# Other orders for the steps of the encoder and the fusion attention

**Profiler page.** One profiled execution on the slowest core, in us unless ns is written; L12 is line 12 of the kernel. 1 busy time (PEld: TensorE's weight loads), 2 busy tenths in 40 slices (PEclk: granted clock), 3 DMA queues, 4 the chain that ended last, 5 costly groups with the idle time before them and its releaser, 6 DMA issues. The chain is left out here.

```text
span 3908.6 us, 56736 instructions
## 1 busy us (share of the span) xinstructions
PE 3559.9 (91%) x21536; PEld 2463.3 (63%) x21536; DVE 2427.1 (62%) x4986; ACT 2121.4 (54%) x3283; POOL 1129.7 (29%) x1040
## 2 busy tenths in 40 slices
PE   4799999999999999999999749999999999939998
PEld 3355555555555555555555447887887887739998
DVE  6566666666666666666665266767767767735443
ACT  0545555454555554545454338778778778714333
POOL 5223232333233322323232231111221221133444
PEclk7899999999999999999999869999999999979999
DMA  7333332333242424332331721111121111116663
GB/s 178 98 102 97 106 104 89 110 95 115 78 116 83 129 66 122 87 114 85 118 91 54 243 72 36 34 45 33 44 51 27 48 47 35 36 55 176 172 171 96
DMA packets 240128, 357.28 MB, mean 91 GB/s; under 512 B 43584, under 2 KB 138080, under 8 KB 235760
## 3 DMA queue, kind: packets, MB, share of 16 engines
q1 hardware_dynamic: 215856, 289.50, 25.5%
q0 software_dynamic: 23232, 63.36, 6.0%
q10 hardware_dynamic: 768, 0.79, 0.1%
HBM read 230.97 MB, written 107.36 MB: 87 GB/s over the span
## 5 line engine op out<-in xcount | busy, mean ns | idle before, releaser
L641 DVE TENSOR_REDUCE mx<-ring 128x2 f32<-128x1024 f32 x768 | 920.5, 1222 | 473.5 <-PE ring L406 467.9
L534 ACT ACTIVATE probs<-ring 128x1024 f32<-128x1024 f32 x768 | 767.6, 1024 | 443.1 <-PE ring L419 435.6
L1765 DVE CUSTOM_DVE_ANT_0 a_ring<-a_ring,a_masks 128x561 f32<-128x561 f32 (+1 forms) x480 | 351.8, 755 | 189.8 <-PE a_ring L1415 187.0
L406 PE MATMUL ring<-k_stack,q_stack 48*128 48x512 f32 x1536 | 374.6, 492 | 70.8 <-DVE mx L641 38.0
L419 PE MATMUL ring<-q_stack,k_stack 64*128 64x512 f32 x1536 | 359.0, 485 | 53.1 <-DVE mx L641 39.7
L1470 ACT ACTIVATE a_ring<-a_ring,a_nmx 128x561 f32<-128x561 f32 (+1 forms) x480 | 334.0, 696 | 133.5 <-DVE a_nmx L1765 128.9
L433 PE MATMUL acc<-probs,vals 128*32 128x512 f32 x3072 | 377.3, 609 | 0.7 <-ACT probs L534 0.7
L1295 POOL TENSOR_SCALAR_AFFINE_SELECT a_probs<-a_probs 128x256 f32<-128x256 f32 (+1 forms) x240 | 95.9, 399 | 919.5 <-ACT a_probs L1508 919.5
L406 PEld LDWEIGHTS ring<-k_stack,q_stack 48*128 48x128 f32 x1536 | 149.7, 195 | 292.4 <-DVE mx L641 94.5
L1508 ACT ACTIVATE a_probs<-a_ring 128x561 f32<-128x561 f32 (+1 forms) x480 | 274.2, 636 | 95.9 <-PE a_ring L1415 93.8
L419 PEld LDWEIGHTS ring<-q_stack,k_stack 64*128 64x128 f32 x1536 | 145.5, 193 | 275.7 <-issue 84.6
(11 more groups left out here) (250 smaller groups left out, 7104.2 us busy)
## 6 DMA issues: line engine op xcount, KB each, us to landing
q_stack<-qk_scratch SPq DMA_DIRECT2D x576, 64.0 KB, 2.4
k_stack<-qk_scratch SPq DMA_DIRECT2D x576, 64.0 KB, 2.4
qk_scratch<-qk_hi SPq DMA_DIRECT2D x32, 768.0 KB, 3.6
qk_scratch<-qk_lo SPq DMA_DIRECT2D x32, 768.0 KB, 5.2
a_q_hm<-a_q_hl SPq DMA_DIRECT2D x48, 280.5 KB
a_k_hh<-a_k_hh SPq DMA_DIRECT2D x48, 280.5 KB
tokens<-h_out SPq DMA_DIRECT2D x33, 384.0 KB, 2.5
h_in<-tokens SPq DMA_DIRECT2D x32, 384.0 KB, 4.1
```

The source lines that it names most:

```text
L406: last = nc.tensor.matmul(buf[:, r, :], q_st[s][terms, t, P * i:P * i + P], k_st[s][terms, t, :], start=True, stop=True)
L534: nc.scalar.activation(probs[n % 2][:, pair:pair + 2, x // 2, :], buf[:, :, :], ACT.Exp, scale=DK ** -0.5).then_inc(act, 1)
L641: nc.vector.tensor_reduce(mx[s][:, i, :].rearrange("p (r t) -> p r t", r=2)[:, :, t], buf[:, :, :], AX, ALU.max).then_inc(dve, 1)
L1765: nc.vector.tensor_tensor_reduce(own, own, masks[0:r, 4 * P - P * i:4 * P - P * i + N], -1.0, LARGEST, ALU.add, ALU.min, nmx[0:r, i, h:h + ...
```

**Starting point.**

| | before |
|---|---|
| time, median of 3 runs | 3890.39 us (3888.38 to 3899.74) |
| profiled execution: time / span | 3910.37 us / 3908.6 us |
| TensorE busy | 3559.9 us (91%) |
| VectorE busy | 2427.1 us (62%) |
| ScalarE busy | 2121.4 us (54%) |
| GpSimd busy | 1129.7 us (29%) |

**Task.**

```python
def layer(h, p):                                   # encoder, 4 times
    q = heads(h @ wq + bq_)
    k = heads(h @ wk + bk_)
    v = heads(h @ wv + bv_)
    scores = jnp.einsum('bhqd,bhkd->bhqk', q, k) / jnp.sqrt(jnp.float32(dk))
    attn = jax.nn.softmax(scores, axis=-1)
    o = jnp.einsum('bhqk,bhkd->bhqd', attn, v)
    ...
    h = _ln(h + o @ wo + bo_, g1_, bn1_)
    ff = jax.nn.relu(h @ w1 + b1_) @ w2 + b2_
    h = _ln(h + ff, g2_, bn2_)
...
dots = jnp.einsum('bhid,bhjd->bhij', q, k) * scale[None, :, None, None]   # fusion attention
dots = jnp.where(diag[None, None], MASK_VAL, dots)
attn = jax.nn.softmax(dots, axis=-1)
out = jnp.einsum('bhij,bhjd->bhid', attn, v)
```

**Patch.** Both strings are replaced by others with the same letters, equally often. No other line changes; numbers of buffers and semaphore values are worked out from the strings.

```diff
-ORDER = "jeehemehememhmepemhemheepheejmeppmememefmepmmfefmjmpjemmfmffefmepemfemfmmpmfmfjjfp"
+ORDER = "hhmjhmeemeemhmehejeehpemepmpejefeepmefmefmfmefmfmefmmpepmjfmmfeefmmfeepmefjmmpmjpm"
...
-A_ORDER = "qqvqqvwmeswmmsswmswmrsvqvvmermsmsrrsprreeeeeeemesmrrpsemmrsmpsmsprsmresmmmsrrspspeerermemlsprssqqqpxrrpeemresmmrrpsseerleeeememsspeperremrsmsmrpmrrsspreeerermmrmsspemsrsmqrsqrpremesrmrmmsmprsrsmrrrspsrqqsprrqqxppeeeemsmmsprrmsmssmprserepreermrmsmrrpsmrsprseeeerrrreeeememrprssreemmsmsprrrsrperreeepemmssmpsmmpsrrrrpprrpsrsrpxrr"
+A_ORDER = "qqqqvwmmsswemmsswmsmsvqmswemmrssvmvsvemmssmrpsermesmrrsrpreereeeerrrememsmmsmprsrsrrseeerrsqqqpxppeemsmmspsemmmrrrsrprsseerreeemrsmmppsmsemsrpsreeereeprlmrsmmplpssreemsmeprrsrremmmsprsrmsqqprrrrpsrsqqqqxprpereeereemmrrmrpssmsrspeeerreemremrrrrsprprrsreeemsmmrpmsmssmpsrsrrreeemmmrrrrprssrspeeermermmsspereepemmrmpssrsrsppppprrrx"
```

More of the change, by code:

```diff
@@ L982, in head_slot @@
     return 2 * slot_of(batch, h // 2) + h % 2
-A_ORDER = "qqvqqvwmeswmmsswmswmrsvqvvmermsmsrrsprreeeeeeemesmrrpsemmrsmpsmsprsmresmmmsrrspspeerermemlsprssqqqpxrrpeemresmmrrpsseerleeeememsspeperremrsmsmrpmrrsspreeerermmrmsspemsrsmqrsqrpremesrmrmmsmprsrsmrrrspsrqqsprrqqxppeeeemsmmsprrmsmssmprserepreermrmsmrrpsmrsprseeeerrrreeeememrprssreemmsmsprrrsrperreeepemmssmpsmmpsrrrrpprrpsrsrpxrr"
+A_ORDER = "qqqqvwmmsswemmsswmsmsvqmswemmrssvmvsvemmssmrpsermesmrrsrpreereeeerrrememsmmsmprsrsrrseeerrsqqqpxppeemsmmspsemmmrrrsrprsseerreeemrsmmppsmsemsrpsreeereeprlmrsmmplpssreemsmeprrsrremmmsprsrmsqqprrrrpsrsqqqqxprpereeereemmrrmrpssmsrspeeerreemremrrrrsprprrsreeemsmmrpmsmssmpsrsrrreeemmmrrrrprssrspeeermermsspereepemmrmpssrsrsppppprrrx"
 ROUTE = ([("r", x) for x in ("stats", "rsqrt", "norm")] + [("r", "gate", i, h) for i, _ in TILES for h in range(4)]
```

**Outcome.** New time over old: 1.0176, so slower.

| | before | after |
|---|---|---|
| median | 3889.39 us (4 runs, 3883.82 to 3899.74) | 3956.61 us (4 runs, 3953.49 to 3964.68) |
| ratio | | 1.0176, 95% interval 1.0149 to 1.0204 |
| span of the profiled execution | 3908.6 us | 3957.1 us |
| mean granted clock of TensorE | 0.948 | 0.915 |

What follows compares the result with a forecast made beforehand. TensorE was taken to bound both changed stages. From 3890 us, the attention gives 7, encoder switches cost 6 and less encoder idle time gives 12: 3877 us, range 3840 to 3908.

Steps and rivals of the forecast that it cites:

- What can pay there is idle time: Encoder: TensorE idles 23 of 400 us, about 120 us over 2,050 us; a tenth of it goes, gaining 12 us.
- The run of seven, and transposes close behind their evictions: Encoder: seven score products against three buffers, and transposes soon after evictions they need, cost 1 us per half turn: 3915 us.
- 7 us from the attention: Fusion attention: three joined runs of value products per batch, 0.3 us each, over 8 batches, gain 7 us.
- 6 us for one more run of score products: Encoder: score runs go from 24 to 25 per half turn; 0.2 us each over 32 half turns loses 6 us.

**Why the prediction was wrong.**

The prediction was 3877 us, range 3840 to 3908, most likely faster; measured were 3956.6 us, 67 us slower.

**The main cause.** In each half turn of the encoder the row maxima are transposed on TensorE, copied by ScalarE and sent by a transfer into a row of the stacked queries, and the first exponential product waits until they have landed. The old order had 5.95 us of other products between the transpose and that product, and no wait. The new order puts the transpose last in the half turn and the first exponential after six short steps. TensorE then waited 23 times in 1,600 us, 56.5 us in all (71.1 us over the whole encoder), where it had not waited there in any of the steady turns before, and its granted clock over this stretch fell from 0.97 to 0.90. With the orders left as changed and only this wait taken away (the row maxima sent elsewhere, so without the softmax's shift) the kernel took 3843.3 us, 113 us less and faster than before. With the first exponentials moved a few steps later, and everything computed, it took 3895.9 us, 61 us less (54 by the ratios to the kernel before).

The wait is the cause that the runs show; how it costs is in two parts. Taken away, it gave back 52.9 us of TensorE's idle time and 59.8 us of its busy time, for the same products. With the exponentials moved, the idle time even rose by 11.0 us, and the busy time fell by 73.5. So much of the price is the clock. But the wait is not all that brings the clock down: without it the clock still fell at 17 boundaries between 300 and 1900 us, for 174 us at 1.2 GHz in all, against 321 us with the wait and 103 us in the kernel before.

**"What can pay there is idle time."** The prediction counted idle time and the cost of switches, and it let a tenth of the idle time go, 12 us in the encoder. Over the encoder it fell by 12.6 us, as forecast. That agreement is in part luck: in 1,600 us the 54.1 us of waits for row maxima to be reduced on VectorE went away altogether, as the reasoning had it, and the 56.5 us of waits for the transfer, which it had put at nothing, came instead. The step that failed is that this decides the time. The prediction took the same products to need the same time but for 6 us of switches; between the first and the last transpose of row maxima they needed 79.7 us more, at a clock of 0.89 instead of 0.96. (Beside the profile of another execution of the old order, with only the attention changed, idle time fell by 19 us and busy time rose by 119.) After one pause of 7.73 us TensorE ran 17 us at a granted 0.51, and behind pauses of 1.2 us stretches of some 14 us at 1.2 GHz follow. In the kernel before, the pauses were 0.2 to 0.9 us each, scattered between score products, and the clock was 0.97.

The Trainium skill, page "TensorE: Matmul & The Clock Gate", section "HAM oscillation — how this bites in real kernels", describes waits for transfers that recur in a loop and slow the clock each time round. This case agrees in part: the clock was 0.90 in the encoder with the recurring wait, beside 1.00 in the steady attention, but it was still 0.95 with the wait taken away and not 0.97.

**"The run of seven, and transposes close behind their evictions."** This was the named way to the slower side, at 3915 us. It asked about buffers and evictions, and not about the one dependency that goes through a transfer. The waits for ScalarE to free a buffer cost 15.5 us in 1,600 us, and without the wait for the transfer the crowded start was still there and the kernel was the fastest of all. So the side was foreseen and the cause was not. The transposes that follow each other closely in the new order may have a share in the clock's fall; that was not tested.

**Who holds the transfer up.** At every second boundary the wait was 2.2 to 7.7 us instead of 0.9 to 1.7. There the new order ends the feed-forward part just ahead of the transpose, so the residual and five transfers of feed-forward weights are issued within 4 us around the row maxima. With these weight loads issued four exponential steps later the waits fell from 56.5 to 27.9 us and the longest from 7.7 to 2.5 us; the kernel took 3922.5 us, about 20 us less by the ratios, with intervals that overlap. The Trainium skill, page "DMA: Bandwidth & Descriptors", section "Queues, rings and completion order", says that a transfer's semaphore is raised on each engine only after all earlier writes of that engine, across its queues. That would make a small transfer land behind large ones issued from another queue, and the 12.5 us from transpose to first exponential beside the loads, against 5.96 without them, agree with it. They would also agree with a transfer that is served slowly because the DMA engines are full (0.96 busy in those 13 us); no run separates the two.

**"7 us from the attention."** The mechanism held and the term was too small by half: 13.9 us between the two traces, and with the attention's order alone the kernel took 3867.1 us, ratio 0.9959 (0.9937 to 0.9981), 16 us. Three joined runs of value products at an estimated 0.3 us in 8 batches would explain 7 of them. For the rest the traces only give a hint: starts of weight loads that wait for exponentials fell from 15.2 to 4.6 us. It was not tested.

**"6 us for one more run of score products."** The encoder's new order is not slower for its switches. Without the wait for the transfer it did 8,871 matmuls in 1,600 us at a clock of 0.95, where before it did 8,624 at 0.97.

**What stays open.** What in the new order brings the clock down where TensorE does not wait for the transfer: at one such boundary pauses of 0.40 and 0.41 us, behind a series of short transposes, were followed by 13.4 us at a granted 0.50 in which it was never idle. And in the order of before, waits of 0.9 us on average for the same transfer, made by moving the transpose of the maxima behind one feed-forward product, cost 13 us and left the clock at 0.99. So a pause of this kind costs more in the new order than in the old one, and the runs do not say why.

**What to carry to other kernels.**

When steps are reordered, write down for every dependency that goes through a transfer how much work of the bounding engine lies between its producer and its consumer, before and after, and which large transfers are issued in the same microseconds; a small transfer with a deadline should not share them. Do not judge an order by the sum of idle time: here it fell by 12.6 us, while the same products took 79.7 us longer at a lower clock. Read the clock beside it. Two independent reorderings are worth timing apart: here one gained 16 us and the other, by difference, lost about 83.

**What the runs showed that was not expected.**

The clock fell behind short pauses. In the new order waits of 1.0 to 1.3 us, with transposes ahead and shorter waits behind, were followed by some 10 to 14 us at 1.2 GHz. With the wait taken away, pauses of about 0.4 us at the same place were still followed by as much at most boundaries, while waits of 0.3 to 1.8 us in the old order were mostly not.

The same encoder code ran at different mean clocks in different executions: 0.97 from 300 to 1900 us in the profile of the kernel before and 0.99 with only the attention changed, 2053.4 us against 2021.1 us between the same marks. So a single profile of this kernel does not settle a difference of 30 us; each ratio above compares several runs of a kernel with several of the kernel before.
